# A transformer block on one core: the second batch's first FFN moved into the lead, an in-place residual in two buffers, new orders for two parts

## The edit

The first FFN of batch 1 (named SECOND in the lead) is taken out of "first" and put into the lists of the lead, with the load of its x. The attention residual is summed in place: x_1 is now two buffers, used by even and odd batches, and x_att is gone. The lists of lead and first are reordered for all five engines. No instruction's shape changes, and the number of "warm" matmuls stays the same (31 in the lead). "body" and "final" keep their lists. Of the diff, the lists of SP, POOL, DVE for "first" and those of ACT are left out here, as are the lines that only rename x_1 to one of its two buffers.

```diff
@@ -21,7 +21,7 @@
 EXP_SET = "natural_log_exp_and_others"
 
 
-LAST, THIS, NEXT = -1, 0, 1
+LAST, THIS, NEXT, SECOND = -1, 0, 1, 2
 
 
 ORDER = {
@@ -29,33 +29,34 @@
         "lead": [
             ("setup", NEXT), ("zt", "a", NEXT), ("m", "a", NEXT), ("warm", 0, 6, NEXT), ("h", "a", NEXT),
             ("out", "a", NEXT), ("warm", 1, 4, NEXT), ("uu", NEXT), ("warm", 1, 5, NEXT), ("zt", "att", NEXT),
-            ("warm", 1, 3, NEXT), ("qk", 0, 0, NEXT), ("qk", 0, 1, NEXT), ("qk", 0, 2, NEXT), ("qk", 0, 3, NEXT),
-            ("v", 0, 0, NEXT), ("qk", 1, 0, NEXT), ("v", 0, 1, NEXT), ("qk", 1, 1, NEXT), ("warm", 1, 6, NEXT),
-            ("qk", 1, 2, NEXT), ("qk", 1, 3, NEXT), ("t", 0, NEXT), ("gl", 0, NEXT), ("warm", 1, 2, NEXT),
-            ("t", 1, NEXT), ("qk", 2, 0, NEXT), ("qk", 2, 1, NEXT), ("warm", 1, 5, NEXT), ("gr", 0, NEXT),
-            ("t", 2, NEXT), ("t", 3, NEXT), ("qk", 2, 2, NEXT), ("qk", 2, 3, NEXT), ("a", 0, NEXT), ("a", 1, NEXT),
-            ("qk", 3, 0, NEXT), ("a", 2, NEXT), ("a", 3, NEXT), ("qk", 3, 1, NEXT), ("v", 0, 2, NEXT),
-            ("nm", 0, NEXT), ("v", 0, 3, NEXT), ("qk", 3, 2, NEXT), ("qk", 3, 3, NEXT), ("a", 4, NEXT),
-            ("s", 0, NEXT), ("a", 5, NEXT), ("s", 1, NEXT), ("a", 6, NEXT), ("gl", 1, NEXT), ("pv", 0, NEXT),
-            ("a", 7, NEXT), ("t", 4, NEXT), ("nm", 1, NEXT), ("v", 1, 0, NEXT), ("t", 5, NEXT), ("t", 6, NEXT),
+            ("qk", 0, 0, NEXT), ("qk", 0, 1, NEXT), ("qk", 0, 2, NEXT), ("qk", 0, 3, NEXT), ("warm", 1, 3, NEXT),
+            ("qk", 1, 0, NEXT), ("qk", 1, 1, NEXT), ("warm", 1, 6, NEXT), ("qk", 1, 2, NEXT), ("qk", 1, 3, NEXT),
+            ("v", 0, 0, NEXT), ("warm", 1, 2, NEXT), ("warm", 1, 5, NEXT), ("t", 0, NEXT), ("gl", 0, NEXT),
+            ("t", 1, NEXT), ("v", 0, 1, NEXT), ("qk", 2, 0, NEXT), ("gr", 0, NEXT), ("t", 2, NEXT), ("t", 3, NEXT),
+            ("qk", 2, 1, NEXT), ("qk", 2, 2, NEXT), ("a", 0, NEXT), ("a", 1, NEXT), ("qk", 2, 3, NEXT),
+            ("qk", 3, 0, NEXT), ("a", 2, NEXT), ("a", 3, NEXT), ("qk", 3, 1, NEXT), ("qk", 3, 2, NEXT),
+            ("nm", 0, NEXT), ("a", 4, NEXT), ("qk", 3, 3, NEXT), ("v", 0, 2, NEXT), ("zt", "a", SECOND),
+            ("s", 0, NEXT), ("m", "a", SECOND), ("gl", 1, NEXT), ("v", 0, 3, NEXT), ("s", 1, NEXT), ("a", 5, NEXT),
+            ("t", 4, NEXT), ("pv", 0, NEXT), ("a", 6, NEXT), ("h", "a", SECOND), ("a", 7, NEXT), ("v", 1, 0, NEXT),
+            ("t", 5, NEXT), ("out", "a", SECOND), ("nm", 1, NEXT), ("t", 6, NEXT),
         ],
         "first": [
             ("s", 2, THIS), ("gr", 1, THIS), ("v", 1, 1, THIS), ("t", 7, THIS), ("pv", 1, THIS), ("s", 3, THIS),
-            ("pv", 2, THIS), ("a", 8, THIS), ("s", 4, THIS), ("a", 9, THIS), ("pv", 3, THIS), ("zt", "a", NEXT),
-            ("s", 5, THIS), ("m", "a", NEXT), ("pv", 4, THIS), ("a", 10, THIS), ("s", 6, THIS), ("h", "a", NEXT),
-            ("a", 11, THIS), ("wp", 0, THIS), ("out", "a", NEXT), ("nm", 2, THIS), ("v", 1, 2, THIS), ("pv", 5, THIS),
-            ("s", 7, THIS), ("a", 12, THIS), ("v", 1, 3, THIS), ("pv", 6, THIS), ("zt", "att", NEXT), ("s", 8, THIS),
-            ("a", 13, THIS), ("qk", 0, 0, NEXT), ("qk", 0, 1, NEXT), ("qk", 0, 2, NEXT), ("pv", 7, THIS),
-            ("v", 0, 0, NEXT), ("qk", 0, 3, NEXT), ("qk", 1, 0, NEXT), ("s", 9, THIS), ("a", 14, THIS),
-            ("pv", 8, THIS), ("a", 15, THIS), ("qk", 1, 1, NEXT), ("qk", 1, 2, NEXT), ("qk", 1, 3, NEXT),
-            ("nm", 3, THIS), ("wp", 1, THIS), ("v", 0, 1, NEXT), ("gl", 0, NEXT), ("v", 0, 2, NEXT), ("s", 10, THIS),
-            ("t", 0, NEXT), ("pv", 9, THIS), ("t", 1, NEXT), ("s", 11, THIS), ("gr", 0, NEXT), ("v", 0, 3, NEXT),
-            ("t", 2, NEXT), ("t", 3, NEXT), ("pv", 10, THIS), ("qk", 2, 0, NEXT), ("s", 12, THIS), ("a", 0, NEXT),
-            ("pv", 11, THIS), ("qk", 2, 1, NEXT), ("a", 1, NEXT), ("s", 13, THIS), ("a", 2, NEXT), ("qk", 2, 2, NEXT),
-            ("pv", 12, THIS), ("qk", 2, 3, NEXT), ("a", 3, NEXT), ("pv", 13, THIS), ("qk", 3, 0, NEXT),
-            ("a", 4, NEXT), ("s", 14, THIS), ("nm", 0, NEXT), ("qk", 3, 1, NEXT), ("qk", 3, 2, NEXT),
-            ("qk", 3, 3, NEXT), ("a", 5, NEXT), ("s", 15, THIS), ("a", 6, NEXT), ("wp", 2, THIS), ("gl", 1, NEXT),
-            ("a", 7, NEXT), ("t", 4, NEXT), ("pv", 14, THIS), ("nm", 1, NEXT), ("t", 5, NEXT), ("t", 6, NEXT),
+            ("v", 1, 2, THIS), ("pv", 2, THIS), ("s", 4, THIS), ("a", 8, THIS), ("pv", 3, THIS), ("a", 9, THIS),
+            ("s", 5, THIS), ("a", 10, THIS), ("pv", 4, THIS), ("a", 11, THIS), ("s", 6, THIS), ("pv", 5, THIS),
+            ("a", 12, THIS), ("nm", 2, THIS), ("s", 7, THIS), ("a", 13, THIS), ("v", 1, 3, THIS), ("pv", 6, THIS),
+            ("zt", "att", NEXT), ("s", 8, THIS), ("a", 14, THIS), ("qk", 0, 0, NEXT), ("qk", 0, 1, NEXT),
+            ("qk", 0, 2, NEXT), ("qk", 0, 3, NEXT), ("s", 9, THIS), ("a", 15, THIS), ("pv", 7, THIS),
+            ("v", 0, 0, NEXT), ("qk", 1, 0, NEXT), ("wp", 0, THIS), ("qk", 1, 1, NEXT), ("qk", 1, 2, NEXT),
+            ("qk", 1, 3, NEXT), ("pv", 8, THIS), ("v", 0, 1, NEXT), ("v", 0, 2, NEXT), ("gl", 0, NEXT),
+            ("nm", 3, THIS), ("pv", 9, THIS), ("t", 0, NEXT), ("t", 1, NEXT), ("s", 10, THIS), ("qk", 2, 0, NEXT),
+            ("qk", 2, 1, NEXT), ("wp", 1, THIS), ("gr", 0, NEXT), ("t", 2, NEXT), ("v", 0, 3, NEXT), ("s", 11, THIS),
+            ("t", 3, NEXT), ("qk", 2, 2, NEXT), ("pv", 10, THIS), ("qk", 2, 3, NEXT), ("a", 0, NEXT), ("s", 12, THIS),
+            ("a", 1, NEXT), ("qk", 3, 0, NEXT), ("pv", 11, THIS), ("s", 13, THIS), ("a", 2, NEXT), ("qk", 3, 1, NEXT),
+            ("pv", 12, THIS), ("a", 3, NEXT), ("qk", 3, 2, NEXT), ("qk", 3, 3, NEXT), ("s", 14, THIS), ("a", 4, NEXT),
+            ("gl", 1, NEXT), ("pv", 13, THIS), ("a", 5, NEXT), ("nm", 0, NEXT), ("s", 15, THIS), ("a", 6, NEXT),
+            ("pv", 14, THIS), ("a", 7, NEXT), ("t", 4, NEXT), ("wp", 2, THIS), ("nm", 1, NEXT), ("t", 5, NEXT),
+            ("t", 6, NEXT),
         ],
         "body": [
             ("pv", 15, LAST), ("t", 7, THIS), ("s", 0, THIS), ("v", 1, 0, THIS), ("v", 1, 1, THIS), ("gr", 1, THIS),
...
@@ -156,31 +157,31 @@
         "lead": [
             ("ln1", "a", NEXT), ("ln2", "a", NEXT), ("zl", NEXT), ("us", NEXT), ("w12", NEXT), ("setup", NEXT),
             ("zt", "a", NEXT), ("m", "a", NEXT), ("uu", NEXT), ("h", "a", NEXT), ("add", "a", NEXT),
-            ("ln1", "att", NEXT), ("ln2", "att", NEXT), ("wq", 0, NEXT), ("zt", "att", NEXT), ("gu2", 0, NEXT),
-            ("qk", 0, 0, NEXT), ("gu2", 1, NEXT), ("qk", 0, 1, NEXT), ("qk", 0, 2, NEXT), ("qk", 0, 3, NEXT),
-            ("qk", 1, 0, NEXT), ("v", 0, 0, NEXT), ("qk", 1, 1, NEXT), ("wq", 1, NEXT), ("v", 0, 1, NEXT),
-            ("qk", 1, 2, NEXT), ("qk", 1, 3, NEXT), ("t", 0, NEXT), ("gl", 0, NEXT), ("t", 1, NEXT),
-            ("qk", 2, 0, NEXT), ("gr", 0, NEXT), ("qk", 2, 1, NEXT), ("t", 2, NEXT), ("t", 3, NEXT), ("a", 0, NEXT),
-            ("a", 1, NEXT), ("a", 2, NEXT), ("a", 3, NEXT), ("qk", 2, 2, NEXT), ("qk", 2, 3, NEXT), ("v", 0, 2, NEXT),
-            ("v", 0, 3, NEXT), ("qk", 3, 0, NEXT), ("qk", 3, 1, NEXT), ("a", 4, NEXT), ("qk", 3, 2, NEXT),
-            ("a", 5, NEXT), ("qk", 3, 3, NEXT), ("a", 6, NEXT), ("gl", 1, NEXT), ("a", 7, NEXT), ("t", 4, NEXT),
-            ("pv", 0, NEXT), ("v", 1, 0, NEXT), ("t", 5, NEXT), ("t", 6, NEXT),
+            ("ln1", "att", NEXT), ("wq", 0, NEXT), ("ln2", "att", NEXT), ("zt", "att", NEXT), ("gu2", 0, NEXT),
+            ("ln1", "a", SECOND), ("qk", 0, 0, NEXT), ("qk", 0, 1, NEXT), ("wq", 1, NEXT), ("qk", 0, 2, NEXT),
+            ("qk", 0, 3, NEXT), ("qk", 1, 0, NEXT), ("qk", 1, 1, NEXT), ("gu2", 1, NEXT), ("qk", 1, 2, NEXT),
+            ("qk", 1, 3, NEXT), ("v", 0, 0, NEXT), ("gl", 0, NEXT), ("t", 0, NEXT), ("t", 1, NEXT), ("v", 0, 1, NEXT),
+            ("qk", 2, 0, NEXT), ("gr", 0, NEXT), ("t", 2, NEXT), ("t", 3, NEXT), ("qk", 2, 1, NEXT), ("a", 0, NEXT),
+            ("ln2", "a", SECOND), ("a", 1, NEXT), ("qk", 2, 2, NEXT), ("a", 2, NEXT), ("a", 3, NEXT),
+            ("qk", 2, 3, NEXT), ("qk", 3, 0, NEXT), ("qk", 3, 1, NEXT), ("a", 4, NEXT), ("qk", 3, 2, NEXT),
+            ("qk", 3, 3, NEXT), ("v", 0, 2, NEXT), ("zt", "a", SECOND), ("m", "a", SECOND), ("gl", 1, NEXT),
+            ("v", 0, 3, NEXT), ("a", 5, NEXT), ("t", 4, NEXT), ("a", 6, NEXT), ("a", 7, NEXT), ("v", 1, 0, NEXT),
+            ("t", 5, NEXT), ("pv", 0, NEXT), ("add", "a", SECOND), ("t", 6, NEXT),
         ],
...
@@ -217,19 +218,19 @@
     },
     "gpsimd": {
         "lead": [
-            ("ul", NEXT), ("b2", NEXT), ("m", "a", NEXT), ("clear", NEXT), ("ud", NEXT), ("gf", NEXT), ("wvl", NEXT),
-            ("wol", NEXT), ("qkn", 0, 0, NEXT), ("qkn", 0, 1, NEXT), ("qkn", 1, 0, NEXT), ("wu", 0, NEXT),
-            ("qkn", 1, 1, NEXT), ("gate", 0, NEXT), ("wu", 1, NEXT), ("qkn", 2, 0, NEXT), ("qkn", 2, 1, NEXT),
-            ("pl", 0, NEXT), ("qkn", 3, 0, NEXT), ("qkn", 3, 1, NEXT), ("gate", 1, NEXT),
```

(83 more changed lines are left out.)

34 lines of the change are left out of this document (16 added, 18 removed).

## The computation

```python
x = x + 0.5 * ffn(layernorm(x), W1, b1, W2, b2, scale)          # "a"
x = x + attention(layernorm(x), Wq, Wk, Wv, Wproj, q_rms_w, k_rms_w, omega, u)   # "att"
x = x + 0.5 * ffn(layernorm(x), W1, b1, W2, b2, scale)          # "c"

def ffn(x, W1, b1, W2, b2, scale):      # hidden 512; m1, m2 are outer products of 16 tokens of x itself
    h = x @ W1.T + scale * einsum('bsd,bhd->bsh', x, m1) + b1
    h = gelu(h)
    return h @ W2.T + scale * einsum('bsh,boh->bso', h, m2) + b2

def attention(x):
    q, k, v = rmsnorm(x @ Wq), rmsnorm(x @ Wk), x @ Wv         # per head
    gate = softplus(k @ unit(u) / 8)
    bias = -(i - j) * softplus(omega) * slope * gate[j]         # causal
    return softmax(q @ k.T / 8 + bias) @ v @ Wproj
```

## Baseline

| what | value |
| --- | --- |
| median of three runs | 755.38 us |
| the profiled execution | 754.96 us, its span 753.2 us |
| PE busy | 729.2 us, 97% of the span |
| PEld busy | 523.1 us, 69% |
| DVE busy | 655.4 us, 87% |
| ACT busy | 643.3 us, 85% |
| POOL busy | 645.4 us, 86% |
| chain of waits that ended last | PE 63%, ACT 17%, DVE 12%, issue 5%, POOL 3% |

### Its profile

The page is one execution under the profiler, slowest core; times in us unless marked ns, Lnnn a source line. Parts: engine busy times, 40 slices in busy tenths (PEclk is TensorE's granted clock), DMA queues, the critical chain, the costliest instruction groups (busy, mean ns, idle before and its releaser), DMA issues.

```text
span 753.2 us, 25090 instructions
## 1 busy us (share of the span) xinstructions
PE 729.2 (97%) x9279; PEld 523.1 (69%) x9279; DVE 655.4 (87%) x2128; ACT 643.3 (85%) x1428; POOL 645.4 (86%) x760
## 2 busy tenths in 40 slices
...
GB/s 176 41 93 80 73 36 138 58 113 33 73 99 100 101 3 125 77 87 87 44 104 63 102 64 72 87 102 103 14 104 84 100 87 26 105 73 113 61 58 29
DMA packets 98561, 60.05 MB, mean 80 GB/s; under 512 B 73566, under 2 KB 85344, under 8 KB 98440
## 3 DMA queue, kind: packets, MB, share of 16 engines
...
...
## 4 chain that ended last, share of the span: by engine, by line
PE 63%; ACT 17%; DVE 12%; issue 5%; POOL 3%; DMA 0%; POOLq 0%; ACTq 0%; DVEq 0%
PE ps L1147 11%; PE ps L1149 10%; PE ps L1148 10%; PE ps L1294 8%; PE ps L1320 7%; PE ps L1321 7%; PE ps L1276 4%; ACT qk L1077 4%; DVE masked L1720 3%; PE ps L1322 3%; DVE ss L1684 2%; ACT pt L1102 2%; ACT qkn L1016 2%; ACT sq L1015 2%; ACT hid L1003 2%
## 5 line engine op out<-in xcount | busy, mean ns | idle before, releaser
L859 POOL TENSOR_TENSOR pt_l<-pt 128x512 f16<-128x512 f32 x366 | 320.2, 904 | 38.5 <-ACT pt L1102 38.2
L1720 DVE CUSTOM_DVE_ANT_0 masked<-ps,causal_row 128x512 f16<-128x512 f32 x480 | 205.8, 486 | 27.5 <-PE ps L1294 26.5
L1102 ACT ACTIVATE pt<-ps 128x512 f32<-128x512 f32 (+1 forms) x384 | 175.1, 534 | 16.6 <-PE ps L1322 16.4
L1320 PE MATMUL ps<-qk 128*128 128x512 f16 (+3 forms) x512 | 146.6, 299 | 0.1
L1321 PE MATMUL ps<-qk 128*128 128x512 f16 (+3 forms) x512 | 146.5, 299 | 0.0
L885 POOL TENSOR_TENSOR qkn<-qkn,rs 128x512 f32<-128x512 f32 x128 | 131.0, 1052 | 13.4 <-ACT rs L1027 12.8
L1147 PE MATMUL ps<-v_buf,pt 128*128 128x65 f16 x1280 | 129.7, 193 | 1.4 <-POOL pt_l L859 0.5
L1148 PE MATMUL ps<-v_buf,pt 128*128 128x65 f16 x1280 | 129.7, 193 | 0.0
L1149 PE MATMUL ps<-v_buf,pt_l 128*128 128x65 f16 x1280 | 129.5, 193 | 0.0
L1147 PEld LDWEIGHTS ps<-v_buf,pt 128*128 128x128 bf16 x1280 | 118.0, 98 | 6.7 <-issue 3.4
L1148 PEld LDWEIGHTS ps<-v_buf,pt 128*128 128x128 bf16 x1280 | 117.5, 98 | 1.8
...
## 6 DMA issues: line engine op xcount, KB each, us to landing
qk<-qk SPq DMA_DIRECT2D x128, 128.0 KB, 2.4
...
qk<-gtt SPq DMA_DIRECT2D x64, 8.0 KB
qk<-nmt SPq DMA_DIRECT2D x64, 2.0 KB
y_hl<-ytt SPq DMA_TRANSPOSE x62, 3.1
```

The costliest lines, as they stand in the source:

```text
L859: g.tensor_tensor(pt_l[:, h % 2, c], pt[:, h % 2, c], pt_h[:, h % 2, c], ALU.subtract).then_inc(s_pt_l, 1)
L1102: a.activation(pt[:, h % 2, c], ps[:, j, 0:width], ACT.Exp).then_inc(s_exp, 1)
L1320: pe.matmul(dst, k1(h)[:, keys], q1(h)[:, kb * P:T], start=True, stop=False)
L1720: ins = d.tensor_tensor_reduce(masked[:, part.unit(s, i)[0], col:col + (ib + 1) * P], part.bank(s, i)[:, col:col + (ib + 1) * P], causal_r ...
```

## Expected

PE was taken to bound nearly everything. "First" 6.4 us shorter less a lead some 4 us later nets 2.4 us; with half-microsecond effects either way, 2.3 us gained, so 753.1 us, range 749.5 to 756.8.

## Measured

New time over old: 0.9969, so close to no change.

The changed kernel takes 753.41 us (median of 13 runs, 752.75 to 753.91), beside 755.5 us of the kernel before in the same comparison. The ratio is 0.9969, 95% interval 0.9961 to 0.9977: 2.1 us or 0.3% faster. The profiled execution spans 751.7 us.

A forecast was written before the change was run, and what follows sets the result against it.

The forecast's parts named there:

- What bounds the kernel, and the ceiling: Whole kernel: PE busy 729.2 of 753.2 us; only its idle time between 20 and 80 us, 6.9 us, can be won.
- The FFN's price on PE, 6.4 us: Moved FFN on PE: 2.6 us hidden layer, 3.3 us bias and output, about half a microsecond of transposes.
- The lead 4 us later, as it would hide 2.4 us of the FFN: Lead: ends some 4 us later, with DVE full around 50 to 70 us; net gain with "first" 2.4 us.
- First 6.4 us shorter: Part "first", where PE is full: shorter by the FFN's PE work that leaves it, 6.4 us.
- The reorderings taken as half a microsecond either way: POOL's uninterrupted key norms may give half a microsecond; DVE's earlier batch 1 statistics and SP's later row clearing may cost as much.
- The prediction's way to the other side, 757.0 us: Added DVE work and Gelu delay first heads' maxima and exponentials, "first" gains a gap: near 757.0 us; slower by over 0.2%: 0.20.
- The x_1 buffers: Two x_1 buffers: remove no wait that the chain shows; no size given.
- The table loads: ACT: the moved FFN brings Gelu and two table loads, which could help delay the first heads' maxima and exponentials; no separate size.

## Looking back

### Why the prediction was right in its total and wrong in its parts

The main cause of the 2.1 us: the first FFN of batch 1 left the part "first", where PE is nearly always busy, and took some 1.5 us of PE's waits around its stages with it, and that part's list was drawn anew so that PE meets no other operand too early in their place. The part "first" fell from 78.09 to 69.80 us, 8.3 us, for 6.4 us of FFN work that moved: 7.9 us in its front half (up to 107.76 us before and 106.44 us after, where PE has done the same stages, the FFN apart) and 0.4 us in its rear. The lead grew by 6.36 us, the FFN's full price, so nothing was won in the lead. The start of PE's work came 0.2 us later and what follows "first" took 0.2 us more, hence 1.5 us between the profiled spans (753.2 and 751.7 us). The medians differ by 2.1 us; the other 0.6 us are the spread between executions, as the profiled one of the kernel before, 754.96 us, lies below its median of 755.5 us. Neither half of the change gave the gain without the other, in the mixtures tried: with the move alone, in the old orders, the kernel took 762.06 us; with the new lead and FFN but the old order of "first" 760.31 us; with the new orders and the FFN put back into "first" at places chosen by hand 774.19 us; with both, 753.41 us. Whether a list of "first" drawn anew around the FFN could gain as much without the move was not tried.

**What bounds the kernel, and the ceiling.** The prediction said that PE bounds it and that only PE's idle time can be won. This held: PE's work is the same and its share 97% before and after. It took PE's idle time between 20 and 80 us, 6.9 us in all, as the ceiling, and expected the FFN to fill 2.4 us of it. That overlap didn't come: 6.6 us of idle are still there. The gain came from 66 to 145 us, where the visible idle time was 1.85 us (0.76 in the front, 1.09 in the rear) and is 0.40 us. The rest of the 1.9 us doesn't show as idle: a matmul of 512 columns is drawn 0.38 us long but the next starts 0.22 us later, so a wait of up to 0.16 us hides in the drawn lengths. Distances between stage starts count it.

**The FFN's price on PE, 6.4 us.** Right in total: 0.47 and 0.46 us for the two small stages, 2.6 us for the hidden layer and 2.90 us for the output where it stands now. The forecast had half a microsecond for the small stages and 3.3 us for the output, read from batch 0's copy, which holds a wait of its own (PE idles 0.22 us at 15.13 us for DVE's low part of the hidden layer); the two misses cancel.

**The lead 4 us later, as it would hide 2.4 us of the FFN.** Wrong: it grew by 6.4 us and hid nothing. The reason given, that DVE is full where the FFN lands, is in the trace (19.80 of 20 us busy from 40 to 60 us, with the FFN's weight builds in the chain at 58 to 60 us). What was missed is the price of the lead's new order: with only the lead in its new order, without the FFN, the lead took 62.76 us, against 61.03 us of the old one. Against that the FFN adds 4.6 us, near the 4 us that were forecast, and in the old order, at the places tried, it adds 11.2 us. By these runs the new order pays 1.7 us to take the FFN in cheaply; whether another order would pay less was not tried.

**First 6.4 us shorter.** Wrong by 1.9 us the other way: it became 8.3 us shorter. Besides its work, the FFN had put its waits into "first": before, PE waited at the FFN's first small product for DVE's low part, and behind the hidden layer for Gelu to free the PSUM banks. PE's waits in the old front, from the table of waits of the kernel before:

```profile
PEld ps L1294 <- ACT hid L1003: 0.5, 2, 0.3
PEld ps L1174 <- DVE z_hl L1520: 0.5, 1, 0.5
PE ps L1147 <- ACT hid L1003: 0.4, 1, 0.4
PE ps L1174 <- DVE z_hl L1520: 0.3, 1, 0.3
```

The columns are the total, the times and the longest. Their full size shows in the distances between starts (timeline of PE, before):

```profile
72.57 0.71 PE L1294 MATMUL ps<-qk 96*128 96x512 f16 x4
73.11 0.38 PE L1320 MATMUL ps<-qk 128*128 128x512 f16 x1
...
77.61 0.22 PE L1322 MATMUL ps<-causal_t,ident 128*128 128x128 f16 x1
78.08 0.62 PE L1174 MATMUL ps<-z_hl,sel 128*128 128x128 f16 x8 [0.26 <-DVE z_hl L1520]
...
84.16 0.95 PE L1294 MATMUL ps<-qk 96*128 96x512 f16 x4
85.50 0.22 PE L1147 MATMUL ps<-wp_h,y_hl 128*128 128x128 f16 x1 [0.39 <-ACT hid L1003]
```

The four row-maxima matmuls of a head take 0.54 us undisturbed (72.57 to 73.11) and 1.34 us in front of the projection (84.16 to 85.50): 0.8 us lost. The matmul before the small product takes 0.47 instead of 0.06 us (77.61 to 78.08): 0.4 us lost. These two places hold 1.2 of the front's 1.5 us. Neither loss is in the new front, and neither stands in the old order once the FFN is out of it, in the runs of 762.06, 760.31 and 756.30 us, which have other waits instead; with the old "first" and the FFN still in it, behind a new lead (763.16 us), both are there again. So the 1.5 us belong to the FFN's stages, and the new order's part is that nothing came in their place. One reservation: at the projection the profile names Gelu, but the transposed operand landed only some 0.3 us before it started, so a part of that 0.8 us would have been a wait for the transfer without Gelu. The rear's 0.4 us belong to its order: it takes 36.9 us wherever the old rear follows the old front, with the FFN in "first" or without.

The two misses, +2.4 and -1.9 us, nearly cancel. The 753.1 us forecast and the 753.41 us measured are close for that reason, and the agreement doesn't vouch for the steps.

**The reorderings taken as half a microsecond either way.** This is the step that failed most. The orders were priced by what they save themselves, half a microsecond won and as much lost again. Their worth is what they prevent: with the FFN gone, the old "first" reaches the output projection of heads 0 to 3 before its transposed operand has landed, waits 3.5 us, and runs what follows at half clock. Of the 6.4 us of work that left, the front gained only 1.5 us. Placing that one projection later on PE and DVE brought the kernel from 760.31 to 756.30 us; of the 2.9 us that remain to the changed kernel, two smaller waits of 1.05 and 1.62 us hold the most. Only the first projection's place was moved by itself; the other differences of the new order were not tried one by one. The prediction's way to the other side, 757.0 us through a gap in the new "first", named a neighbour of this; the gap belongs to the old order, not to the new.

**The x_1 buffers.** They were said to remove no wait in the chain. All the kernels tried have them, so their price alone wasn't measured. They are what allows the move: the sum of batch 1's FFN is written while batch 0's residual is still needed.

**The half clock.** In the run with the new lead and the old order of "first" (760.31 us), the granted clock was 1.00 from 84 to 88 us, then PE waited 3.5 us, and it was 0.62 on average from 92 to 96 us: part of that stretch at the lower of its two levels, 1.2 GHz, part at 2.4 GHz. The projection's matmuls of 128 columns started every 0.11 us (92.66, 92.77, 92.88), where the kernel before has 0.055 us (85.50, 85.55, 85.61), and the stage took 2.5 instead of 1.34 us. The Trainium skill, "TensorE: Matmul & The Clock Gate", section "Wait — 56ns, not 53.3ns?", gives 106.7 ns from start to start at 128 columns with the slow clock and 55.6 ns with the fast one; the trace agrees with both, 0.11 and 0.055 us.

**The table loads.** The FFN brings ACT a load of 1.28 us before Gelu and one after it, wherever it stands. The Trainium skill, "ScalarE: Activation LUTs", section "What ACT_TABLE_LOAD costs", gives 1283 ns for the load and about 1380 ns more for a drain. The load agrees. The drain doesn't show here, and 1.28 us is the whole price: before the change the copy ahead of the load ends at 81.61 us, the load starts at 81.63, and the first Gelu at 82.93, right behind it.
